# Spectral norms laid out over 21 partitions and scanned on VectorE, more idle matmuls at the head, and new orders on five engines

### What is the reference?

```python
x = layernorm(x + causal_attention(x))      # 16 heads of 8, keys and values from a latent of 32
x = layernorm(x + low_rank_mlp(x))          # 128 -> 32 -> 512, gelu, 512 -> 32 -> 128
x = layernorm(x + recurrence(x))            # h = h @ A.T + x @ B.T over time, y = h @ C.T
x = layernorm(x + gated_mlp(x))             # silu(x Wg) * (x Wu), then Wd, integer weights / 127

# A, B and C of the recurrence are divided by their largest singular value:
for _ in range(10):
    v = W.T @ u;  v = v / (norm(v) + 1e-12)
    u = W @ v;    u = u / (norm(u) + 1e-12)
v = W.T @ u;  v = v / (norm(v) + 1e-12)
sigma = u @ (W @ v)
```

### What does the change do?

- The three rows of 21 squared norms are made by three matmuls against a column of ones, as 21 partitions with three elements. GpSimd takes all roots of that tile in one power, and two TensorE transposes bring the roots and the squares back to three partitions in the misc bank.
- The 21 scales, before 21 dependent steps of GpSimd, are one scan of VectorE that reads the roots from PSUM. The reciprocal of the last square reads PSUM also. The constant `pick` and its sets are gone.
- Nine idle matmuls in place of six stand before the first score tile. The later single ones are ten (`warm_ctx`) and six (`warm_scores`) as before, in other places; three fewer of them stand between the third and fourth score tile.
- The lists of all engines are reordered, in attention and in the stages behind it, with the same steps otherwise. The middles of the lists, the tails behind attention among them, are cut below.

```diff
-WARM_START, WARM_ROWS = 5, 6
...
-MISC = [("spectral", 1), ("spectral", 2), ("spectral", 3), ("max_t", 0, 0), ("max_t", 0, 1), ("spectral", 4),
-        ("max_t", 1, 0), ("max_t", 1, 1), ("spectral", 5), ("spectral", 6), ("max_t", 2, 0), ("max_t", 2, 1),
-        ("max_t", 3, 0), ("ctx_t", 0), ("max_t", 3, 1), ("ctx_t", 1), ("ctx_t", 2), ("spectral", 7),
-        ("power", 0), ("power", 1), ("power", 2), ("power", 3), ("power", 4), ("power", 5), ("power", 6),
-        ("power", 7)]
+WARM_START, WARM_ROWS = 5, 9
+
+
+MISC = [("spectral", 1), ("spectral", 2), ("spectral", 3), ("spectral", 4), ("max_t", 0, 0), ("spectral", 5),
+        ("max_t", 0, 1), ("spectral", 6), ("max_t", 1, 0), ("spectral", 8), ("max_t", 1, 1), ("max_t", 2, 0),
+        ("max_t", 2, 1), ("max_t", 3, 0), ("ctx_t", 0), ("ctx_t", 1), ("max_t", 3, 1), ("ctx_t", 2),
+        ("spectral", 7), ("power", 0), ("power", 1), ("power", 2), ("power", 3), ("power", 4), ("power", 5),
+        ("power", 6), ("power", 7)]
...
-LAST_MASKS = [(0, 0), (1, 0), (3, 0), (0, 1), (2, 0), (1, 1), (3, 1)]
+LAST_MASKS = [(0, 0), (3, 0), (1, 0), (2, 0), (0, 1), (1, 1), (3, 1)]
...
-        pick = sb("pick", [P, 3, 3])
         minus_half = sb("minus_half", [P, 1])
-        halves = sb("halves", [3, NORMS])
+        halves = sb("halves", [NORMS, 3])
...
-        nsq = sb("nsq", [3, NORMS])
-        nrm = sb("nrm", [3, NORMS])
+        nsq = sb("nsq", [NORMS, 3])
+        nrm = sb("nrm", [NORMS, 3])
         scales = sb("scales", [3, NORMS])
...
-            nc.gpsimd.memset(pick[:, :, :], 0.0).then_inc(s_const, 1)
-            pool.wait_ge(s_const, 6)
-            for i in range(3):
-                nc.gpsimd.memset(pick[:, i, i:i + 1], 1.0).then_inc(s_const, 1)
             nc.gpsimd.memset(minus_half[:, :], -0.5).then_inc(s_const, 1)
             nc.gpsimd.memset(halves[:, :], 0.5).then_inc(s_const, 1)
...
-            nc.gpsimd.tensor_tensor(root_gain[:, :], gain[:, :], halves[:, 0:1], ALU.pow)._wait_ge(s_const, 11).then_inc(s_po, 1)
+            nc.gpsimd.tensor_tensor(root_gain[:, :], gain[:, :], halves[0:3, 0:1], ALU.pow)._wait_ge(s_const, 7).then_inc(s_po, 1)
...
             def roots():
                 nc.gpsimd.tensor_tensor(nrm[:, :], nsq[:, :], halves[:, :], ALU.pow)._wait_ge(s_mr, misc_freed("spectral", 6)).then_inc(s_po, 1)
 
-            def scale(k):
-                before = ones[0:3, 0:1] if k == 0 else scales[:, k - 1:k]
-                nc.gpsimd.tensor_scalar(scales[:, k:k + 1], before, eps_scaled[:, :], nrm[:, k:k + 1],
-                                        ALU.mult, ALU.add)._wait_ge(s_po, k + 3).then_inc(s_po, 1)
-
             def sigma(step):
 
                 if step == 0:
                     nc.gpsimd.tensor_tensor(sig[:, 0:1], scales[:, NORMS - 2:NORMS - 1], scales[:, NORMS - 1:NORMS],
-                                            ALU.mult)._wait_ge(s_po, NORMS + 3).then_inc(s_sig, 1)
+                                            ALU.mult)._wait_ge(s_mr, misc_freed("spectral", 8)).then_inc(s_sig, 1)
...
-            mask(0, 0); mask(0, 1); mask(0, 3); mask(0, 2); even_products(); odd_products(); mask(1, 0); roots()
-            mask(1, 1); scale(0); scale(1); scale(2); scale(3); scale(4); scale(5); scale(6); mask(1, 3); mask(1, 2)
-            scale(7); scale(8); scale(9); scale(10); mask(2, 0); mask(2, 1); scale(11); mask(2, 3); mask(2, 2)
-            scale(12); scale(13); scale(14); scale(15); scale(16); scale(17); scale(18); scale(19); scale(20)
-            sigma(0); sigma(1); sigma(2); root(0, 0); root(0, 1); root(0, 2); root(0, 3); root(1, 0); root(1, 1)
-            root(1, 2); root(1, 3); root(2, 0); root(2, 1); root(2, 2); root(2, 3); root(3, 0); root(3, 1); root(3, 2)
...
+            even_products(); odd_products(); roots(); mask(0, 0); mask(0, 1); sigma(0); sigma(1); sigma(2); mask(0, 3)
+            mask(0, 2); mask(1, 0); mask(1, 1); mask(1, 3); mask(1, 2); mask(2, 0); mask(2, 1); mask(2, 3); mask(2, 2)
...
-                    copy(nsq[:, :], misc[0:3, 0:NORMS]).then_inc(s_mr, 1)
+                    copy(nsq[:, :], misc[0:NORMS, 0:3]).then_inc(s_mr, 1)
...
-            copy_w1(); place(0); place(1); load_wi(); copy_spectral(3); copy_m4(); copy_max(0, 0); copy_max(0, 1)
-            dequant(0); exp(0); exp(1); exp(2); exp(3); exp(4); copy_max(0, 2); copy_max(0, 3); exp(5); exp(6); exp(7)
-            exp(8); exp(9); copy_spectral(4); dequant(1); dequant(2); copy_max(1, 0); copy_max(1, 1); exp(10); exp(11)
-            exp(12); copy_max(1, 2); copy_max(1, 3); exp(13); exp(14); copy_spectral(5); exp(15); exp(16); exp(17)
...
+            copy_w1(); place(0); place(1); load_wi(); copy_spectral(3); copy_m4(); copy_spectral(4); copy_max(0, 0)
+            copy_max(0, 1); dequant(0); exp(0); exp(1); exp(2); exp(3); copy_spectral(5); dequant(1); exp(4)
+            copy_max(0, 2); copy_max(0, 3); dequant(2); exp(5); copy_spectral(6); exp(6); exp(7); copy_max(1, 0)
+            copy_max(1, 1); exp(8); exp(9); exp(10); exp(11); exp(12); exp(13); exp(14); copy_max(1, 3)
...
             def sigma_recip():
-                v.reciprocal(sig[:, 1:2], nsq[:, NORMS - 1:NORMS])._wait_ge(s_mr, misc_freed("spectral", 6)).then_inc(s_sig, 1)
+                v.reciprocal(sig[:, 1:2], misc[0:3, 2 * NORMS - 1:2 * NORMS])._wait_ge(s_mf, misc_filled("spectral", 8)).then_inc(s_sig, 1)
+                v.tensor_tensor_scan(scales[:, :], eps_scaled[:, 0:1].to_broadcast([3, NORMS]), misc[0:3, 0:NORMS], 1.0,
+                                     ALU.mult, ALU.add)._wait_ge(s_po, 2).then_inc(s_mr, 1)
...
-            negate(3, 0); negate_low(3, 0); reduce(35); reduce(36); reduce(37); reduce(38); ctx_recip(0); reduce(39)
-            negate(3, 1); negate_low(3, 1); copy_ctx(1); ctx_norm(0); mask_last(0, 0); copy_max(3, 2); copy_max(3, 3)
-            mask_last(1, 0); copy_ctx(2); ctx_recip(1); mask_last(3, 0); ctx_norm(1); mask_last(0, 1); mask_last(2, 0)
...
+            negate(3, 0); negate_low(3, 0); reduce(35); reduce(36); reduce(37); reduce(38); reduce(39); negate(3, 1)
+            copy_ctx(1); negate_low(3, 1); ctx_recip(0); ctx_norm(0); mask_last(0, 0); ctx_recip(1); ctx_norm(1)
+            mask_last(3, 0); mask_last(1, 0); mask_last(2, 0); copy_max(3, 2); copy_max(3, 3); copy_ctx(2)
+            ctx_recip(2); mask_last(0, 1); ctx_norm(2); mask_last(1, 1); mask_last(3, 1); copy_last_ctx(0)
...
                 elif i == 6:
                     pe.wait_ge(s_mo, 2)
-                    pe.wait_ge(s_const, 9)
                     for m in range(3):
-                        last = mm(misc[0:3, 0:NORMS], pick[:, m, :], moments_sb[:, m, :], start=(m == 0), stop=(m == 2))
+                        last = mm(misc[0:NORMS, m:m + 1], moments_sb[:, m, :], ones[:, 0:1], start=True, stop=True)
                     last.then_inc(s_mf, 1)
+                elif i == 8:
+                    tr(misc[0:3, 0:NORMS], nrm[:, :], ident[0:NORMS, 0:NORMS])._wait_ge(s_po, 3)
+                    tr(misc[0:3, NORMS:2 * NORMS], nsq[:, :], ident[0:NORMS, 0:NORMS]).then_inc(s_mf, 1)
...
-            s1(0); s1(1); s1(2); warm_ctx(1); warm_ctx(2); warm_ctx(3); s1(3); s1(4); spectral(3); s1(5); s1(6); s1(7)
-            warm_ctx(4); max_t(0, 0); warm_ctx(5); s1(8); warm_ctx(6); s1(9); s2(0); s2(1); s2(2); warm_ctx(7)
-            warm_ctx(8); s2(3); warm_ctx(9); s2(4); s1(10); s1(11); max_t(0, 1); s1(12); s1(13); warm_ctx(10); s2(5)
...
-            s2(26); s2(27); ctx_t(0); s2(28); s1(39); s2(29); pv(1, 3); pv(1, 2); s2(30); s2(31); s2(32)
-            warm_scores(0); pv(2, 0); pv(2, 1); max_t(3, 1); pv(2, 3); pv(2, 2); s2(33); s2(34); s2(35); ctx_t(1)
-            s2(36); warm_scores(1); s2(37); warm_scores(2); warm_scores(3); warm_scores(4); s2(38); s2(39); ctx_t(2)
-            pv(3, 0); pv(3, 3); pv(3, 1); pv(3, 2); warm_scores(5); residual(0, 0); residual(0, 1); spectral(7)
...
+            s1(0); s1(1); s1(2); spectral(3); s1(3); s1(4); s1(5); warm_ctx(1); warm_ctx(2); s1(6); spectral(4); s1(7)
+            warm_ctx(3); max_t(0, 0); s1(8); warm_ctx(4); warm_ctx(5); s1(9); s2(0); s2(1); s1(10); s2(2); s1(11)
+            s2(3); spectral(5); s1(12); s2(4); max_t(0, 1); s1(13); s1(14); warm_ctx(6); warm_ctx(7); s1(15); s2(5)
+            spectral(6); s1(16); s2(6); s1(17); s2(7); max_t(1, 0); s2(8); s1(18); s2(9); s1(19); s2(10); spectral(8)
+            s1(20); s2(11); s1(21); s2(12); warm_ctx(8); s2(13); warm_ctx(9); warm_ctx(10); s2(14); s1(22)
...
+            s2(25); s1(37); s1(38); s2(26); s2(27); s1(39); s2(28); pv(1, 2); s2(29); ctx_t(0); residual(0, 0)
+            residual(0, 1); s2(30); s2(31); s2(32); warm_scores(0); warm_scores(1); s2(33); ctx_t(1); s2(34); pv(2, 0)
+            pv(2, 3); max_t(3, 1); pv(2, 1); pv(2, 2); s2(35); s2(36); warm_scores(2); s2(37); ctx_t(2); s2(38)
+            s2(39); warm_scores(3); warm_scores(4); spectral(7); pv(3, 0); pv(3, 3); pv(3, 1); pv(3, 2)
```

(97 more changed lines are left out.)

### What does the profiler show before the change?

The page is one execution under the profiler, slowest core; times in us unless marked ns, Lnnn a source line. Parts: engine busy times, 40 slices in busy tenths (PEclk is TensorE's granted clock), DMA queues, the critical chain, the costliest instruction groups (busy, mean ns, idle before and its releaser), DMA issues.

```text
span 102.2 us, 2296 instructions; the slowest of 8 cores (99.3 to 102.2 us)
## 1 busy us (share of the span) xinstructions
PE 92.6 (91%) x725; PEld 62.0 (61%) x725; DVE 71.2 (70%) x277; ACT 53.0 (52%) x126; POOL 43.2 (42%) x92
## 2 busy tenths in 40 slices
PE   4959999999999999999759999999999999899950
PEld 1234973565464655356216537797869899699950
DVE  4717800899899989998963954863356798955761
ACT  2314423029998997499812967448996200134300
POOL 6950099890044029978987100610133000431330
PEclk9999985999999999999999999999999999999999
DMA  1930043741222221012000000000000000000001
GB/s 8 196 129 0 13 90 97 214 132 39 51 51 51 51 57 23 2 40 39 6 0 0 3 6 0 0 0 0 0 6 0 0 0 0 0 0 6 26 26 55
DMA packets 3751, 3.63 MB, mean 35 GB/s; under 512 B 948, under 2 KB 3164, under 8 KB 3740
## 3 DMA queue, kind: packets, MB, share of 16 engines
q1 hardware_dynamic: 3020, 1.98, 8.3%
q10 hardware_dynamic: 592, 1.38, 5.2%
q0 software_dynamic: 128, 0.13, 0.6%
HBM read 1.64 MB, written 0.26 MB: 19 GB/s over the span
## 4 chain that ended last, share of the span: by engine, by line
PE 79%; DVE 8%; DMA 4%; issue 3%; POOL 2%; POOLq 1%; SPq 0%; DVEq 0%
PE bank_s L943 9%; PE bank_ctx L981 9%; PE bank_s L963 9%; PE bank_s L1173 6%; DMA wq<-wq_in 4%; PE bank_s L1134 4%; PE bank_s L857 4%; PE bank_misc L899 3%; PE bank_misc L1014 3%; PE bank_s L1183 3%; PE bank_misc L1173 2%; PE bank_s L1090 2%; PE bank_s L864 2%; PE bank_s L865 2%; DVE summed L721 2%
## 5 line engine op out<-in xcount | busy, mean ns | idle before, releaser
L721 DVE CUSTOM_DVE_ANT_0 summed<-bank_s,fence 128x384 bf16<-128x384 f32 (+2 forms) x64 | 27.2, 485 | 6.2 <-PE bank_s L943 6.1
L527 POOL TENSOR_TENSOR rstd<-mv,minus_half 128x1 f32<-128x1 f32 x16 | 8.6, 549 | 34.5 <-DVE mv L800 34.2
L616 ACT ACTIVATE probs<-bank_s 128x512 f32<-128x512 f32 x40 | 20.5, 594 | 4.7 <-PE bank_s L963 4.5
L963 PE MATMUL bank_s<-qk_all 128*128 128x384 bf16 (+2 forms) x64 | 13.2, 300 | 0.0
L943 PE MATMUL bank_s<-qk_all 128*128 128x384 bf16 (+2 forms) x64 | 13.0, 300 | 0.1
L981 PE MATMUL bank_ctx<-probs,v_aug 128*9 128x128 f32 (+3 forms) x128 | 10.7, 434 | 1.8 <-DVE ctx_sb L763 1.7
L522 POOL TENSOR_SCALAR_AFFINE_SELECT probs<-probs 128x512 f32<-128x512 f32 x12 | 7.3, 630 | 6.9 <-ACT probs L616 6.9
L963 PEld LDWEIGHTS bank_s<-qk_all 128*128 128x128 bf16 x64 | 5.2, 98 | 5.7 <-ACT probs L616 2.2
L795 DVE BATCH_NORM_STATS2 stats<-bank_s 128x6 f32<-128x128 f32 x16 | 4.5, 292 | 5.7 <-PE bank_s L1083 3.5
L943 PEld LDWEIGHTS bank_s<-qk_all 128*128 128x128 bf16 x64 | 5.1, 99 | 5.4 <-DVE row_max L721 3.0
L803 DVE TENSOR_SCALAR xn<-bank_s,mv,rstd 128x128 f32<-128x128 f32 x16 | 6.3, 405 | 2.7 <-POOL rstd L527 2.5
(11 more groups left out here) (177 smaller groups left out, 192.2 us busy)
## 6 DMA issues: line engine op xcount, KB each, us to landing
qk_all<-parts SPq DMA_DIRECT2D x40, 32.0 KB
wi<-wi_in ACTq DMA_DIRECT2D x1, 576.0 KB, 5.1
wabc<-wabc_in ACTq DMA_DIRECT2D x1, 384.0 KB, 5.7
xT<-xT_in ACTq DMA_DIRECT2D x1, 256.0 KB, 3.6
out<-xn SPq DMA_DIRECT2D x4, 64.0 KB, 1.6
qk_all<-parts ACTq DMA_DIRECT2D x4, 32.0 KB
qk_all<-parts POOLq DMA_DIRECT2D x4, 32.0 KB, 2.3
w<-w_in SPq DMA_DIRECT2D x1, 80.0 KB, 5.4
```

The costliest lines, as they stand in the source:

```text
L527: nc.gpsimd.tensor_tensor(rstd[:, stage, i:i + 1], mv[:, stage, i, 1:2], minus_half[:, :], ALU.pow)._wait_ge(s_aggr[stage], i + 1).then_in ...
L616: nc.scalar.activation(dst, src, ACT.Exp, scale=SCALE)._wait_ge(s_s2, k + 1).then_inc(s_exp, 1)
L721: last = v.tensor_tensor_reduce(out=parts_of_tile(summed, k, tile)[b][3], in0=scores, in1=fence[:, SEQ - cols:SEQ], scale=1.0, scalar=MASK ...
L963: last = mm(dst, keys_of(n, h)[:, j * P:(j + 1) * P], queries_of(n, h)[:, j * P:SEQ], start=True, stop=not in_psum)
```

### What were the times without the change?

| | before |
|---|---|
| median of 2 runs | 103.52 us (103.36 to 103.69) |
| the profiled execution's time | 103.79 us |
| span of its slowest core (spans of all: 99.3 to 102.2) | 102.2 us |
| TensorE busy | 92.6 us (91%) |
| VectorE busy | 71.2 us (70%) |
| ScalarE busy | 53.0 us (52%) |
| GpSimd busy | 43.2 us (42%) |
| share of the chain that ended last: PE, DVE, DMA, POOL | 79%, 8%, 4%, 2% |

### What was expected?

VectorE was taken as the limit through attention, TensorE as nearly full from about 62 us. Sum: 103.5 + 0.6 (idle matmuls) + 0.3 (scan, transposes) - 1.5 (attention's end) - 0.3 (tail) = 102.6 us, range 101.0 to 104.2.

### Faster or slower?

The kernel now needs 0.96% less time.

| | after |
|---|---|
| median of 20 runs, beside it 19 of the kernel before | 102.85 us (before in the same runs: 103.69 us) |
| ratio to before, 95% interval | 0.9904 (0.9869 to 0.9938) |
| the profiled execution's time | 102.43 us |
| span of its slowest core (spans of all: 99.6 to 100.9) | 100.9 us |
| TensorE, VectorE, ScalarE, GpSimd busy | 91.2, 72.1, 52.8, 33.0 us |

What follows compares the result with a forecast made beforehand.

Steps and rivals of the forecast that it cites:

- The scan and the transposes: Two small TensorE transposes and one VectorE scan added: together about 0.5 us, part inside the full stage, counted as +0.3 us.
- That little of GpSimd's work is on the path: Scale steps and root: almost 10 us off GpSimd, little of it on the path, since the reductions did not wait.
- The gain of 1.5 us at 50 to 56 us: End of attention: copying the context before the low negation and issuing two score tiles ahead of the products saves about 1.5 us.
- The three idle matmuls: At the head, three more cost 0.7 us if the clock is back, 1.3 us if not; counted as +0.6.
- The tail: Stages behind attention: new orders move work on a full TensorE; -0.3 us counted for shorter gaps.
- The way to the other side: Nine idle matmuls at lower clock on slowest core (+1.3), late last-maxima copies hold up score tiles, gain 0.5: 104.6 us.

### Why the total was right and its parts were not

**The sum came out, 102.6 us forecast and 102.85 us measured, with two parts in the wrong account and one missed.** That the total fits is in part luck: the gain came from a step that was put at nothing, and a cost of 1.3 to 1.7 us on good cores, forecast as 0.6, hardly showed on the slowest. The main cause of the measured gain is that GpSimd no longer holds VectorE up at the end of attention. With the new norms alone (21 partitions, one power, one scan), put into the kernel before, the ratio was 0.983 (0.973 to 0.994), and the stretch from the last reduction to the end of the exponentials fell from 9.58 to 8.52 us. The full change has 8.45 us there. The scan and the transposes, forecast at +0.3 us, made the reductions 0.2 us longer (31.28 against 31.09 us), which fits.

**That little of GpSimd's work is on the path was the wrong step.** The prediction took almost 10 us off GpSimd and counted nothing for it, since the reductions did not wait for it. They did not. But VectorE negates each set of row maxima in two short instructions, a high and a low part, and the low one, eight elements a partition, took 1.46 us because GpSimd was running: a scale step and then two masks, ending at 51.55 us, the negation at 51.58. With no scale steps between the masks it took 0.55 us, and the high negation ahead of it 0.47 us in place of 0.62; these 1.06 us are the whole of the gain in that stretch. The Trainium skill, "SBUF — State Buffer", section "SBUF: two separate sides", says that VectorE and GpSimd share one pair of ports under an exclusive lock, held for a full instruction. The trace agrees in the ends: the negations of over a microsecond ended with GpSimd's instruction, to 0.03 us (21.59 and 21.56 us at a memset, 43.90 and 43.88 us at two masks). But the 1.46 us spans more than one instruction, and VectorE did not get in between them; what decides that at a border is open.

**The gain of 1.5 us at 50 to 56 us was credited to the new order.** 1.1 us came, and 1.06 of it came without the order. Copying the context ahead of the negation and issuing two score tiles early add 0.07 us (8.52 to 8.45 us). I had read 1.46 us as the price of the instruction, to be moved aside; it was a wait, and the other half of the change removed it. The new order without the new norms was not run, so what it would have saved by itself is not shown; on top of the norms it saved next to nothing here. ScalarE's wait did shrink from 3.93 to 2.44 us, but with the norms alone it was already 2.87 us on one core.

**The three idle matmuls were priced at their own length.** 0.6 us forecast, 0.65 us measured at the first reduction. Not foreseen: they move VectorE's first negation into a 1.81 us memset of GpSimd, and it takes 1.33 us on six of eight cores, and 1.19 us on a seventh, where before 1.58 us was seen on one. With six idle matmuls in the kernel after, an undisturbed core took 82.3 to 82.4 us from its first idle matmul to its last VectorE instruction, in place of 83.7 to 84.1 us, and the kernel took 101.92 us (ratio 0.980, 0.970 to 0.990). Nine alone in the kernel before gave a ratio of 1.0044 (1.0001 to 1.0088). With the memset cut in four the negation took 0.36 to 0.58 us on six cores and 1.33 us on one, so it is for GpSimd's memset that it waits.

**A sum for a good core is not the sum for the slowest.** Norms -0.85 us, orders -0.2 us, idle matmuls +1.3 to +1.7 us: a core of the full change is, from its first idle matmul on, 0.1 to 0.7 us slower than an undisturbed one of before (83.7 to 84.1 against 83.4 to 83.6 us). Yet the kernel is faster, since a call ends with its slowest core: over 9 executions of before and 17 of after, the fastest core's span went on average from 99.0 to 99.4 us, the slowest's from 101.8 to 101.1 us. Before, five of eight cores had met something: two ran their idle matmuls at about half clock (2.58 and 2.68 us for 1.46), one met the memset, and on two a transfer of row maxima came late at 40 us, so that TensorE stood 0.67 and 0.60 us, and the shifted low negation met a pair of masks. Core 1 of the kernel before:

```profile
40.52 0.81 PE L963 MATMUL bank_s<-qk_all 128*128 128x512 bf16 x4 [0.67 <-DMA qk_all<-max_rows]
41.59 0.42 DVE L721 CUSTOM_DVE_ANT_0 summed<-bank_s,fence 128x256 bf16<-128x256 f32 x1 [0.77 <-PE bank_s L943]
...
42.61 1.29 DVE L736 SCALAR_TENSOR_TENSOR neg_max<-row_max,neg_max 128x8 bf16<-128x8 f32 x1
42.67 1.21 POOL L522 TENSOR_SCALAR_AFFINE_SELECT probs<-probs 128x512 f32<-128x512 f32 x2
```

So of what these two lost in the reductions (1.7 us), about 0.8 is the transfer and the rest the masks. The five summed to 84.6 to 85.0 us. (Only one execution of each kernel has such timelines, so how often a core is caught is not settled. Nor is the price fixed: on the cores that met the memset with six idle matmuls in the kernel after, it was 0.5, 0.8 and 1.6 us.) After, seven cores pay for the memset (1.19 to 1.33 us), and the eighth has the lower clock, misses the memset for that reason (0.21 us for its first negation) and sums to 84.01 us, no worse than the others. In this execution no core of after stood long for a transfer of row maxima either (0.27 us at most). Whether the change has a part in that is not shown; with the memset cut in four, the same orders had 0.96 us on one core.

**The tail.** Forecast -0.3 us. The new orders made the stretch from the first layer-norm statistics to the end 0.7 us shorter (35.84 to 35.12 us), and cost 0.4 us just ahead of it (5.19 to 5.59 us) and 0.2 us in the reductions (31.28 us with the norms alone, 31.48 us with the new orders as well, on the best cores). Which of the moved steps does what was not tried. Right in sign, and near in size once both are counted: the kernel after with six idle matmuls sums to 82.3 us on a good core, the norms alone to 82.5 us, which leaves the new orders 0.2 us in all.

**The way to the other side** that the prediction named, nine idle matmuls at the lower clock on the slowest core and late copies of the last maxima, came about in its first half only. The lower clock stretched nine matmuls to 3.20 us on one core, 1.1 us more, but that core missed the memset. In 8 of 17 executions of after, the slowest core was one with the lower clock (4 of 9 before), so the cost was in both kernels. The copies of the last maxima behind four maskings held nothing up: at 53.99 us VectorE had stood 0.26 us for the maxima from TensorE before it copied them.

### What carries over to other kernels?

A short VectorE instruction that lasts as long as GpSimd's neighbour is a wait, and it is not in the list of waits: compare the lengths of one instruction over its places and over the cores before taking one of them for its price. Where two engines collide, a small shift of one (three idle matmuls) is worth more than its own length, in either direction. And on eight cores, compare the slowest core with the slowest and the best with the best, since a change can lose on the good cores and still win. Before a late core is put down to one collision, look for what shifted it: here a late transfer stood ahead of it on two of five.
